# A cross-network tower: other engine orders in the second chunk, and two kinds of DMA moved to ScalarE's queue

## The edit

In SyncE's program `store_x0t` and `load_far` are gone, and ScalarE issues them on its own DMA queue, between its other work; `load_h1` gets a wait for the store. In the second chunk (c = 1) and before it, GpSimd, ScalarE, VectorE and TensorE take the pieces of `product0`, `rest0`, `product_out`, `hidden`, `rest_out`, `layer0` and `outer` in another order.

```diff
@@ SyncE
-            def store_x0t(i, u):
-            ...
-            def load_far(i, u):
-            ...
             def load_h1(i, u):
+                sp.wait_ge(x0t_stored[u], uses(i, u, 32))
                 sp.wait_ge(z0t_stored[u], uses(i, u, 64))
@@ SyncE, ahead
-                if has(c + 4):
-                    store_x0t(c + 4, u)
                 if c >= 1:
                     store_z1t(c - 1, 1 - u)
-                if has(c + 4):
-                    load_far(c + 4, u)
@@ SyncE, start
             sp.wait_ge(w0_done, 1)
-            store_x0t(1, 1)
-            load_far(1, 1)
-            store_x0t(0, 0)
-            store_x0t(2, 0)
-            load_far(2, 0)
...
             load_h1(0, 0)
-            store_x0t(3, 1)
-            load_far(3, 1)
             store_z0t(1, 1)
             load_h1(1, 1)
-            store_x0t(4, 0)
-            load_far(4, 0)
             store_z0t(2, 0)
@@ GpSimd
             rest0(pool, nc.gpsimd, 2)
+            product_out(pool, nc.gpsimd, 0, 0)
+            hidden_lo(1, 1)
+            rest_out(pool, nc.gpsimd, 0, 0)
             product0(pool, nc.gpsimd, 3)
-            product_out(pool, nc.gpsimd, 0, 0)
             sum0(2)
             rest0(pool, nc.gpsimd, 3)
-            hidden_lo(1, 1)
-            rest_out(pool, nc.gpsimd, 0, 0)
             product_out(pool, nc.gpsimd, 1, 1)
@@ ScalarE
+            def store_x0t(i, u):
+                act.wait_ge(near_done, i + 1)
+                fields = near[0:F, u, :].unsqueeze(1).to_broadcast([F, SH, P])
+                nc.scalar.dma_start(x0t_dram[i, 0:PR, :].rearrange("(j f) n -> f j n", j=SH), fields).then_inc(x0t_stored[u], 16)
+                nc.scalar.dma_start(x0t_dram[i, PR:XR, :], near[0:XR - PR, u, :]).then_inc(x0t_stored[u], 16)
+            def load_far(i, u):
+                act.wait_ge(x0t_stored[u], uses(i, u, 32))
+                wait(act, p0_lo_done, i - 1)
+                ...
+                nc.scalar.dma_start(far[0:PR, u, :, :], shifted).then_inc(far_in[u], 16)
@@ ScalarE, step1
                     take_near(c + 4, u)
+                    store_x0t(c + 4, u)
                 if c >= 2:
                     relu12(c - 1)
                 take_x0(c + 1, 1 - u, c + 1)
                 hidden_hi(c + 1, 1 - u)
                 pairs_hi(c + 1, 1 - u)
+                if has(c + 4):
+                    load_far(c + 4, u)
@@ ScalarE, start
             take_near(1, 1)
+            store_x0t(1, 1)
+            store_x0t(0, 0)
             take_chunk(2)
             take_x0(0, 0, 0)
             product_hi_first(0)
             product_hi_first(1)
+            load_far(1, 1)
             take_z0(0)
             relu0(0)
             hidden_hi_first()
             take_near(2, 0)
+            store_x0t(2, 0)
             take_chunk(3)
             product_hi(1, 1)
             take_near(3, 1)
+            store_x0t(3, 1)
+            load_far(2, 0)
             take_chunk(4)
+            load_far(3, 1)
             take_z0(1)
             relu0(1)
             product_hi(2, 0)
             take_near(4, 0)
+            store_x0t(4, 0)
             take_z0(2)
             relu0(2)
-            product_hi(3, 1)
+            load_far(4, 0)
+            take_x0(1, 1, 1)
             pairs_hi(0, 0)
-            take_x0(1, 1, 1)
             hidden_hi(1, 1)
             take_chunk(5)
+            product_hi(3, 1)
             take_z0(3)
             relu0(3)
+            relu12(0)
             pairs_hi(1, 1)
             product_hi(4, 0)
-            relu12(0)
@@ VectorE, second chunk
-                        if (c, q) == (1, 0):
-                            z0_add(3)
-                        if (c, q) == (1, 1):
+                        if (c, q) == (1, 2):
                             add_zo(0, F)
                             finish_z(0, 0, F)
-                        if (c, q) == (1, 2):
+                        if (c, q) == (1, 5):
+                            z0_add(3)
+                        if (c, q) == (1, 7):
+                            turn1(0, 0)
                             turn0(3, 1)
...
@@ TensorE, second chunk
-                        if (c, q) == (1, 0):
+                        if (c, q) == (1, 2):
+                            turn_x0(5, 1)
+                        if (c, q) == (1, 3):
+                            outer(0)
+                        if (c, q) == (1, 6):
                             layer0(3)
-                        if (c, q) == (1, 2):
-                            outer(0)
-                        if (c, q) == (1, 4):
-                            turn_x0(5, 1)
-                        if (c, q) == (1, 8):
+                        if (c, q) == (1, 9):
                             outer(1)
-                        if (c, q) == (1, 11):
+                        if (c, q) == (1, 12):
                             layer0(4)
-                        if (c, q) == (1, 14):
+                        if (c, q) == (1, 15):
                             outer(2)
```

More of the change, by code:

```diff
@@ L804, in take_near @@
                 nc.scalar.activation(near[0:PR, u, :], xa_ps[0:PR, 0:P], ACT.Copy).then_inc(near_done, 1)
+            def store_x0t(i, u):
[6 more added lines that the diff above has]
+                wait(act, p0_lo_done, i - 1)
+                rows = x0t_dram[i, 2:2 + PR, :]
+                shifted = bass.AP(tensor=rows.tensor, offset=rows.offset, ap=[[P, PR], [SH * P, NT], [1, P]])
+                nc.scalar.dma_start(far[0:PR, u, :, :], shifted).then_inc(far_in[u], 16)
             def product_hi(i, u):
@@ L1068, in between @@
                             turn0(2, 0)
-                        if (c, q) == (1, 0):
-                            z0_add(3)
-                        if (c, q) == (1, 1):
+                        if (c, q) == (1, 2):
                             add_zo(0, F)
                             finish_z(0, 0, F)
-                        if (c, q) == (1, 2):
+                        if (c, q) == (1, 5):
+                            z0_add(3)
+                        if (c, q) == (1, 7):
+                            turn1(0, 0)
                             turn0(3, 1)
[L1076 to L1080, removed]
+                        if (c, q) == (1, 9):
+                            add_zo(1, F + 5 * UNIT)
+                        if (c, q) == (1, 11):
                             z0_add(4)
-                        if (c, q) == (1, 12):
+                        if (c, q) == (1, 13):
                             turn0(4, 0)
@@ L1224, in step1 @@
                             layer0(2)
-                        if (c, q) == (1, 0):
-                            layer0(3)
-                        if (c, q) == (1, 2):
-                            outer(0)
-                        if (c, q) == (1, 4):
-                            turn_x0(5, 1)
-                        if (c, q) == (1, 8):
+                        if (c, q) == (1, 2):
[3 more added lines that the diff above has]
+                        if (c, q) == (1, 6):
+                            layer0(3)
+                        if (c, q) == (1, 9):
                             outer(1)
-                        if (c, q) == (1, 11):
+                        if (c, q) == (1, 12):
                             layer0(4)
-                        if (c, q) == (1, 14):
+                        if (c, q) == (1, 15):
                             outer(2)
```

## The program it belongs to

```python
e = jnp.stack([tbl_f[ids[:, f]] for f in range(39)], axis=1)     # 512 x 39 x 16
x0 = h = e
for W, b in ((W0, b0), (W1, b1), (W2, b2)):                      # W0: 200x39x39, W1, W2: 200x39x200
    z = jnp.einsum('bfd,bgd,ofg->bod', x0, h, W) + b[None, :, None]
    h = jax.nn.relu(z)
    xs.append(h)
z = jnp.sum(jnp.concatenate(xs, axis=1), axis=2)                 # 512 x 600
h = jnp.concatenate([z, dense_ctx], axis=1)
h = jnp.maximum(h @ W_top1 + b_top1, 0.0)
h = jnp.maximum(h @ W_top2 + b_top2, 0.0)
y = h @ W_top3
```

## The kernel as it stood

| | |
|---|---|
| time, median of 3 runs | 2436.26 us (2434.85 to 2436.57) |
| profiled execution: its own time, and its span | 2437.44 us, 2435.7 us |
| TensorE matmuls busy | 2355.2 us (97% of the span) |
| VectorE busy | 1914.0 us (79%) |
| GpSimd busy | 1442.0 us (59%) |
| ScalarE busy | 570.5 us (23%) |
| mean of one product / rest of outer rows on GpSimd (L375 / L379, 128x1280) | 2957 / 2980 ns |
| mean of one product / rest of layer 0 on GpSimd (L375 / L379, 117x896) | 2120 / 2143 ns |
| chain of work that ended last | TensorE 91%, GpSimd 3%, DMA 2%, issue 2% |
| TensorE's idle time before 165 us, by what it waited for | x0w from ScalarE (the gathers before it) 60.1 us, hT from GpSimd 4.4, po_lo from GpSimd 3.5, others 4.3 |
| TensorE's idle time after 165 us, all waits listed | 5.9 us |

### Profiler output for the unedited kernel

The page is one execution under the profiler, slowest core; times in us unless marked ns, Lnnn a source line. Parts: engine busy times, 40 slices in busy tenths (PEclk is TensorE's granted clock), DMA queues, the critical chain, the costliest instruction groups (busy, mean ns, idle before and its releaser), DMA issues.

```text
span 2435.7 us, 46395 instructions
## 1 busy us (share of the span) xinstructions
PE 2355.2 (97%) x11673; PEld 2055.2 (84%) x11673; DVE 1914.0 (79%) x5381; ACT 570.5 (23%) x1446; POOL 1442.0 (59%) x1041
## 2 busy tenths in 40 slices
PE   0899999999999999999999999999999999999999
PEld 0788888888888888888887888888888888888886
DVE  5567777777888777888887878878788787887884
ACT  4322232222222222223223111111111111111111
POOL 7678866888768887666657434444344443434440
PEclk9999999999999999999999999999999999999999
DMA  6433333333443334444446322221212212122110
GB/s 174 98 86 80 83 87 79 86 80 82 95 104 82 84 81 90 106 104 99 101 104 156 88 53 49 47 55 43 53 48 49 55 43 54 45 51 54 42 41 1
DMA packets 429819, 183.84 MB, mean 75 GB/s; under 512 B 148473, under 2 KB 427354, under 8 KB 429763
## 3 DMA queue, kind: packets, MB, share of 16 engines
q1 hardware_dynamic: 424771, 182.00, 32.3%
q0 software_dynamic: 4992, 1.29, 0.6%
HBM read 160.06 MB, written 23.10 MB: 75 GB/s over the span
## 4 chain that ended last, share of the span: by engine, by line
PE 91%; POOL 3%; DMA 2%; issue 2%; SPq 1%; DVE 0%; ACT 0%; DVEq 0%; ACTq 0%; POOLq 0%
PE y_ps L1208 18%; PE y_ps L1209 18%; PE y_ps L1211 18%; PE y_ps L1210 18%; PE zo_ps L1192 9%; PE zo_ps L1193 4%; PE z_ps L1182 3%; POOL area L632 2%; PE z_ps L1183 2%; PE zo_ps L1194 1%; POOL po_lo L379 0%; DMA z_turned<-z_turn 0%; POOL area L375 0%; DMA x_turned<-area 0%; DMA area<-w_dram 0%
## 5 line engine op out<-in xcount | busy, mean ns | idle before, releaser
L1038 DVE SCALAR_TENSOR_TENSOR acc<-y_ps,x,acc 128x200 f32<-128x200 f32 x4736 | 1650.0, 418 | 402.0 <-PE y_ps L1211 385.9
L1208 PE MATMUL y_ps<-w_hi,hT 128*128 128x500 f32 (+1 forms) x2048 | 800.8, 391 | 4.4 <-DMA w_st<-w_stack 2.8
L1209 PE MATMUL y_ps<-w_hi,hT 128*128 128x500 f32 (+1 forms) x2048 | 787.0, 384 | 0.0
L1211 PE MATMUL y_ps<-w_st,hT 126*128 126x500 f32 (+1 forms) x2048 | 786.2, 384 | 0.0
L1210 PE MATMUL y_ps<-w_lo,hT 128*128 128x500 f32 (+1 forms) x2048 | 784.8, 383 | 0.0
L638 POOL TENSOR_TENSOR hT<-h_raw,hT 128x128 fp32r<-128x128 f32 x127 | 58.7, 462 | 745.5 <-ACT hT L834 745.5
L1208 PEld LDWEIGHTS y_ps<-w_hi,hT 128*128 128x128 f32 x2048 | 390.0, 190 | 72.0 <-DVE acc L1038 5.7
L1211 PEld LDWEIGHTS y_ps<-w_st,hT 126*128 126x128 f32 x2048 | 385.6, 188 | 70.3
L1210 PEld LDWEIGHTS y_ps<-w_lo,hT 128*128 128x128 f32 x2048 | 385.2, 188 | 70.0
L1209 PEld LDWEIGHTS y_ps<-w_hi,hT 128*128 128x128 f32 x2048 | 390.0, 190 | 57.4
L379 POOL TENSOR_TENSOR po_lo<-area,po_hi 128x1280 fp32r<-128x1280 f32 x128 | 381.5, 2980 | 46.8 <-ACT po_hi L841 46.2
(11 more groups left out here) (116 smaller groups left out, 1425.0 us busy)
## 6 DMA issues: line engine op xcount, KB each, us to landing
area<-z_turned SPq DMA_DIRECT2D x384, 175.5 KB
area<-x_turned SPq DMA_DIRECT2D x63, 409.5 KB
z_turned<-z_turn SPq DMA_DIRECT2D x512, 28.0 KB, 1.6
h_raw<-z_turned SPq DMA_DIRECT2D x127, 64.0 KB
h_raw<-z_turned SPq DMA_DIRECT2D x381, 21.0 KB
area<-w_dram SPq DMA_DIRECT2D x38, 200.0 KB, 4.5
near_out<-x_turned SPq DMA_DIRECT2D x128, 58.5 KB
area<-z_turned SPq DMA_DIRECT2D x128, 58.5 KB
```

The lines of the kernel that those rows point to most:

```text
L1038: nc.vector.scalar_tensor_tensor(out=to, in0=part, scalar=scale, in1=to if f >= 2 else zo_sb[:, u, f * O:(f + 1) * O], op0=ALU.mult, op1=A ...
L1208: nc.tensor.matmul(y, hT[:, u, 0, :], w_hi[:, cols], start=True, stop=False)
L1209: nc.tensor.matmul(y, hT[:, u, 1, :], w_hi[:, cols], start=False, stop=False)
L1211: nc.tensor.matmul(y, hT[0:RS, u, 2, :], w_st[0:RS, cols], start=False, stop=True).then_inc(y_done, 1)
```

## Timing with the edit

New time over old: 1.0059, so slower.

| | before | after |
|---|---|---|
| time, median | 2436.41 us (2434.85 to 2439.54, 4 runs) | 2452.32 us (2449.39 to 2455.74, 4 runs) |
| profiled execution: its own time, and its span | 2437.44 us, 2435.7 us | 2455.74 us, 2454.0 us |

The ratio of the times is 1.0059, with a 95% interval of 1.0046 to 1.0072: the kernel became 15.9 us slower.

What follows compares the result with a forecast made beforehand. The prediction took TensorE, busy 97% of the span, to bound the kernel. It summed -5.9 + 3 - 2 + 1.7 = -3.2 us to forecast 2432.7 us, with a range of 2427.5 to 2437.5 us.

Steps and rivals of the forecast that it cites:

- later waits are small: TensorE's waits after the first two chunks and just behind: claimed small; no size given.
- three more DMA issues per step on ScalarE: Added DMA issues on ScalarE, 23% busy: claimed to cost nothing.
- The rival: ScalarE's store ahead of its ReLU delays VectorE's transposes 0.1 us in some 60 steps: 2441 us; no separate chance given.
- The 4.42 us wait for the split of the hidden rows: TensorE's wait in the second chunk: claimed to go, with the slow pass 5.9 us.
- The new wait for GpSimd's outer rest: Second chunk: GpSimd done near 108.5 us, TensorE there near 105.3 us; a new wait of about 3 us.
- The four store issues on the start-up chain: Issues ahead of ScalarE's first rounding of products, 0.36 to 0.5 us each: plus 1.7 us.
- The waits behind: TensorE's waits behind the new wait, for GpSimd's products: claimed to shrink by about 2 us in sum.
- The pass at a low granted clock: Seven-tile layer-0 pass at clock 0.63, taking 3.6 us instead of 2.1: claimed to go.
- Another such stretch: The later clock loss: half a microsecond more gain if it shrinks, outside the main sum.
- A second queue as a cause: The experiments' rival, not the prediction's: a second DMA queue in use slows SyncE's transfers, whatever ScalarE's order; no chance given.

## Afterwards

### Why the prediction was wrong

**The cause of the loss.** The kernel after is 15.9 us slower because ScalarE issues the store of the transposed input ahead of the previous chunk's ReLU, which delays that ReLU by 0.98 us, in 20 steps of layer 1 where the ReLU lies on a closed ring of waits. These are the steps that also prepare a piece of layer 2's weights early (the list `EARLY`). The ring goes from the ReLU through VectorE's transposes, SyncE's queue, the load of the early weights and their rounding on ScalarE back to the next ReLU. By the traces these 20 steps lost 18.7 us (4.76 over chunks 27 to 31, 13.97 over chunks 43 to 57); less the 3.5 us that the kernel after was ahead at chunk 26, this leaves 15.2 us at chunk 62. With the ReLU put first in just these steps the kernel took 2435.51 us against 2436.43 us before; with it put first in all other steps and not in these, 2452.67 us. The kernel before with its ReLU 0.63 us later, and no DMA moved, took 2448.81 us.

**The step that failed.** The prediction said that later waits are small, and that three more DMA issues per step on ScalarE, 23% busy, should cost nothing. A small wait on TensorE was no sign of slack. In the early steps before the change VectorE's transpose had waited for the ReLU 15 times, 15.1 us in all, and in no other step, while TensorE's waits for VectorE came to 0.6 us. A round of the ring takes 20.28 us in the mean after the change; without the 0.98 us it would take 19.30 us, and an ordinary step took 19.12 us before. So the ring was already as long as a step, and nearly all of 0.98 us per round was bound to show. ScalarE's idle time did not help either, as most of it lay in one place in the ring: in one such step before the change it waited 8.75 us for the early weights, and what it does just behind that wait is on the path.

**The rival was named, but mis-sized.** The prediction gave this as its strongest way to a slower time: the store ahead of the ReLU holds up VectorE's transposes, by 0.1 us in each of some 60 steps, for 2441 us. The traces show about 0.94 us (18.7 us over 20 steps) in a third of the steps, and none in the rest. The sentence had the mechanism; the question which steps have a ReLU that something waits for was not put to the trace. The list of waits of VectorE, not of TensorE, would have answered it.

**What held in the second chunk, and what did not.** The 4.42 us wait for the split of the hidden rows went. The new wait for GpSimd's outer rest, forecast at about 3 us, was 3.11 us. The four store issues on the start-up chain, forecast at 1.7 us, moved the first layer-1 matmul by 1.69 us (70.86 to 72.55 us). The waits behind shrank by 3.3 us (1.56, 1.06 and 1.99 us became 0.47 and 0.82 us), where 2 us were forecast. Three things came out otherwise. The pass at a low granted clock, 1.5 us of the forecast gain, did not go but moved behind the new wait: there the clock was 0.59, and the outer product took 4.42 us against 2.73 us for one without a wait. Another such stretch, at 0.61, went instead, from 144 us on: from the start of its outer product to the next layer-0 pass it was 11.48 us before and 9.87 us after, where the prediction allowed half a microsecond. And a layer-0 pass in the first chunk had a new wait of 1.05 us for GpSimd's rest, which the prediction did not have. Together the fourth chunk stood 3.7 us earlier, against a forecast of 3.2 us for the whole kernel; that the sums lie so close is in part luck.

**What the runs do not settle.** With the ring mended the kernel should end some 3 us ahead. With the ReLU first in the 20 steps it measured 0.9996 (0.9986 to 1.0006) of the time before, with the ReLU first in every step 1.0003 (0.9994 to 1.0013), so no gain is shown. In its profiled execution the first of these keeps a lead of 3.0 us to the end of layer 1 and ends at a span of 2432.4 us against 2435.7. The second loses 4.5 us at the last chunk of layer 1, as the changed kernel lost 4.9 us, in one VectorE add that took 6 us (next section but one), and ends at 2435.6 us. Two of the six traces have so long an add; how often it comes in other executions is not known. It does not explain the loss of the change: with the ReLU first in the other steps only, the add took 1.09 us, and the span was still 2451.5 us.

**A second queue as a cause was ruled out.** With the ReLU first in every step and the same issues on ScalarE's queue, the kernel took 2436.52 us against 2436.43 us before. SyncE's 200 KB loads of weights landed 4.5 us after their issue in the median before the change, and 4.4 us after it. The Trainium skill, page "DMA: Bandwidth & Descriptors", section "Issuing engines are not separate DMA queues", says that DMAs from all engines interleave on the same 16 DMA engines, and that spreading them over issuing engines saves only the sequencer's time to initiate them. The traces agree: what the move took from SyncE and gave to ScalarE was issue time, 0.98 us a step for the store, and what counted was where on ScalarE it fell.

### What to carry to other kernels

Before moving DMA issues to an idle engine, look for what stands just behind the place where they go, and who waits for it: here 0.98 us ahead of a ReLU cost 18.7 us, and behind it nothing that the medians show. Ask of each stage with other work (here 20 of 64 steps) whether its waits close into a ring; here a ring as long as the step showed as small waits on VectorE, which is not the bottleneck, before it cost anything. ScalarE's 23% mean busy time said nothing about slack on this ring.

### What the runs showed of the hardware

A VectorE add of two SBUF tiles (`finish_z`, L1048, 128x200) took 6.42 us near the end of layer 1 in the kernel after. These are VectorE's and GpSimd's rows of that time:

```profile
1329.95 4.05 DVE L1038 SCALAR_TENSOR_TENSOR acc<-y_ps,x,acc 128x200 f32<-128x200 f32 x12
1334.03 6.42 DVE L1048 TENSOR_TENSOR z_sum<-acc 128x200 f32<-128x200 f32 x1
...
1332.27 3.01 POOL L379 TENSOR_TENSOR po_lo<-area,po_hi 128x1280 fp32r<-128x1280 f32 x1
1335.21 5.02 POOL L358 TENSOR_TENSOR w_lo<-area,w_hi 128x400 fp32r<-128x400 f32 x5
```

It began during one GpSimd operation and ended only when the five behind it, which followed without a gap, were done. In the kernel before the same add got in after one operation:

```profile
1318.82 1.49 DVE L1048 TENSOR_TENSOR z_sum<-acc 128x200 f32<-128x200 f32 x1
```

The adds that read PSUM (L1038) took 416 ns in the mean beside GpSimd's work just before, from 1330.2 to 1334 us, as they did over the whole span. With the ReLU first in every step this last add took 5.99 us, in the four other traces 1.09 to 1.51 us. In all six it began during the same GpSimd operation of 3.0 us (L379), so what decides whether it gets in behind that one is open. The Trainium skill, page "SBUF — State Buffer", section "SBUF: two separate sides", says that VectorE and GpSimd share one pair of SBUF ports under an exclusive lock, and that a VectorE operation with two SBUF inputs is blocked while a GpSimd operation that reads SBUF holds it. The two rows agree, and add that the wait can go on over several GpSimd operations in a row. TensorE's longest wait for VectorE in this trace, 4.9 us, follows this add.
